# Reordering TensorE's instruction stream in both feed-forwards of a macaron block

**Profiler page.** One profiled execution on the slowest core, in us unless ns is written; L12 is line 12 of the kernel. 1 busy time (PEld: TensorE's weight loads), 2 busy tenths in 40 slices (PEclk: granted clock), 3 DMA queues, 4 the chain that ended last, 5 costly groups with the idle time before them and its releaser, 6 DMA issues.

```text
span 107.7 us, 2215 instructions; the slowest of 8 cores (107.1 to 107.7 us)
## 1 busy us (share of the span) xinstructions
PE 99.1 (92%) x810; PEld 53.3 (49%) x810; DVE 80.8 (75%) x198; ACT 73.6 (68%) x165; POOL 45.1 (42%) x95
## 2 busy tenths in 40 slices
PE   5999999999968798999899999999999999999970
PEld 2496767677632433333223323131633898686650
DVE  5985494887849979998999879967630688494761
ACT  3536545765483579999999988989988723537540
POOL 6593299905089999930101010100000022699920
PEclk9999999999999999999999999999999999999996
DMA  3530000000000000000000000000000000000002
GB/s 72 131 135 0 0 6 0 3 0 0 0 12 0 0 0 0 0 0 6 0 0 0 0 0 0 6 0 0 0 0 6 0 0 3 6 0 0 0 5 92
DMA packets 1018, 1.30 MB, mean 12 GB/s; under 512 B 112, under 2 KB 880, under 8 KB 1008
## 3 DMA queue, kind: packets, MB, share of 16 engines
q1 hardware_dynamic: 720, 0.92, 3.1%
q10 hardware_dynamic: 288, 0.25, 0.7%
HBM read 0.91 MB, written 0.26 MB: 11 GB/s over the span
## 4 chain that ended last, share of the span: by engine, by line
PE 65%; DVE 13%; ACT 10%; POOL 6%; issue 3%; DVEq 0%; POOLq 0%
PE ps L813 10%; PE ps L1100 9%; PE ps L1088 7%; DVE nmax L587 7%; PE ps L844 5%; PE ps L885 5%; ACT probs L782 4%; PE ps L891 4%; PE ps L834 4%; PE ps L1116 4%; PE ps L1066 4%; PE ps L1039 3%; PE ps L896 2%; PE ps L863 2%; ACT qkst L645 2%
## 5 line engine op out<-in xcount | busy, mean ns | idle before, releaser
L587 DVE TENSOR_REDUCE nmax<-ps 128x2 f32<-128x1024 f32 x32 | 37.5, 1218 | 4.0 <-PE ps L1066 3.9
L782 ACT ACTIVATE probs<-ps 128x512 f32<-128x512 f32 x62 | 32.6, 609 | 3.0 <-PE ps L1088 2.8
L813 PE MATMUL ps<-warm 128*128 128x128 bf16 (+1 forms) x176 | 24.8, 265 | 1.4 <-POOL warm L281 1.1
L1088 PE MATMUL ps<-qmst,qkst 64*128 64x512 bf16 x64 | 17.3, 381 | 0.5 <-ACT qmst L645 0.2
L813 PEld LDWEIGHTS ps<-warm 128*128 128x128 bf16 x176 | 13.7, 104 | 7.2 <-issue 4.3
L295 POOL TENSOR_TENSOR rstd<-var,minus_half 128x2 f32<-128x2 f32 x6 | 4.3, 724 | 23.2 <-DVE var L400 23.1
L1066 PE MATMUL ps<-qkst 64*128 64x512 bf16 x64 | 13.3, 382 | 0.8 <-DVE qkst L578 0.6
L1100 PE MATMUL ps<-probs,vst 128*32 128x512 f32 x96 | 12.8, 604 | 0.1
L1088 PEld LDWEIGHTS ps<-qmst,qkst 64*128 64x128 bf16 x64 | 4.9, 93 | 13.5 <-ACT probs L782 10.0
L1039 PE MATMUL ps<-ident_bf,tok 128*128 128x128 bf16 x96 | 8.1, 220 | 2.1 <-POOL tok L258 1.1
L1039 PEld LDWEIGHTS ps<-ident_bf,tok 128*128 128x128 bf16 x96 | 5.5, 97 | 8.6 <-ACT probs L782 5.3
(11 more groups left out here) (137 smaller groups left out, 171.7 us busy)
## 6 DMA issues: line engine op xcount, KB each, us to landing
larges<-large SPq DMA_DIRECT2D x1, 384.0 KB, 3.4
out<-x SPq DMA_DIRECT2D x2, 128.0 KB, 1.7
smalls<-small SPq DMA_DIRECT2D x1, 132.0 KB, 2.8
x<-x ACTq DMA_DIRECT2D x1, 128.0 KB, 2.8
x<-x SPq DMA_DIRECT2D x1, 128.0 KB, 2.5
smalls<-small ACTq DMA_DIRECT2D x1, 113.5 KB, 3.0
```

The costliest lines, as they stand in the source:

```text
L587: nc.vector.tensor_reduce(nmax[:, p, lt], ps[:, bank:bank + 2, :], AX_X, ALU.max, negate=True).then_inc(s("s_used"), 1)
L782: nc.scalar.activation(probs[:, of % SLOTS, S * at:S * at + S], ps[:, bank, :], ACT.Exp, scale=SCALE)\
L813: nc.tensor.matmul(ps[:, bank, 0:columns], warm[:, 0:P], warm[:, 0:columns], start=True, stop=True)
L1088: last = nc.tensor.matmul(ps[:, bank, :], qkst[rows, p, 1, P * at:P * at + P], qmst[rows, p, :], start=True, stop=True)
```

**Timings so far.**

- Time, median of 3 runs: 109.73 us (109.69 to 115.37)
- Profiled execution, its own time: 109.53 us
- Its span (slowest core, core 7): 107.7 us
- Spans of the eight cores: 107.1 to 107.7 us
- Mean granted TensorE clock, by core: 0.990 to 1.000
- PE busy: 99.1 us (92%), of it 24.8 in 176 fillers (line 813)
- DVE, ACT, POOL busy: 80.8, 73.6, 45.1 us
- PE's share of the chain that ended last: 65%

**Task.**

```python
def _coupling_net(h, w1, b1, w2, b2, w3, b3, w4, b4):
    h = _gelu(h @ w1 + b1)      # 128 -> 128
    h = _gelu(h @ w2 + b2)      # 128 -> 64
    h = _gelu(h @ w3 + b3)      # 64 -> 32
    return jax.nn.sigmoid(h @ w4 + b4)   # 32 -> 1
global_context = x.mean(axis=1, keepdims=True)
gf = _global_net(global_context, ...)    # two gelu layers, a sigmoid
out = x
for _ in range(3):
    tf = _coupling_net(out, ...)
    combined = 0.7 * gf + 0.3 * tf
    coupling = 0.1 + adaptive_range * (combined - 0.5) * 2.0
    out = out + coupling * _twist(out)   # permutes and negates channels
x = x + 0.5 * _L0_ffn_ref(_layernorm(x), ...)
x = x + _L0_attn_ref(_layernorm(x), ...)
x = x + 0.5 * _L0_ffn_ref(_layernorm(x), ...)
```

**Change tried.** TensorE's order and the filler counts change in both feed-forwards, and in the second one ScalarE's gelu of half 1's second layer is issued before the global network's tanh. In the later cycles the transposes of the next cycle's z of half 0 go one before and one behind layer 4 of half 1. No arithmetic is changed.

```diff
-EARLY_WARM, FIRST_WARM, START_WARM = (1, 3), (4, 3, 7), (6, 2, 5, 2, 4, 7)
-CYCLE_WARM = 8, 3, 2, 3, 7
+EARLY_WARM, FIRST_WARM, START_WARM = (1, 3), (3, 4), (6, 2, 5, 2, 5, 3)
+CYCLE_WARM = 11, 3, 3, 3, 5
@@ scalar, feed_forward(n)
                 gelu3(first, 0)
-                global3(n)
-                gelu2(first, 1)
+                if n:
+                    gelu2(first, 1)
+                    global3(n)
+                else:
+                    global3(n)
+                    gelu2(first, 1)
                 tanh(first, 0)
@@ tensor, first_cycle()
                 mean(0, 1)
+                keep_warm(FIRST_WARM[0], P)
                 turn_half(0, 0, 0)
                 product_z(0, 1)
                 pe.wait_ge(s("rest_in"), 16)
                 global1(0)
-                product_u(0, 0, 0)
                 layer2(0, 0)
                 turn_half(0, 0, 1)
                 global2(0)
-                product_u(0, 0, 1)
                 layer3(0, 0)
                 global3(0)
-                product_u(0, 1, 0)
+                product_u(0, 0, 0)
+                product_u(0, 0, 1)
                 layer2(0, 1)
                 layer4(0, 0)
-                keep_warm(FIRST_WARM[0], P)
+                keep_warm(FIRST_WARM[1], P)
                 layer3(0, 1)
+                product_u(0, 1, 0)
                 product_u(0, 1, 1)
-                keep_warm(FIRST_WARM[1], P)
+                turn_z(0, 1, 0, 0)
                 layer4(0, 1)
-                keep_warm(FIRST_WARM[2], P)
+                turn_z(0, 1, 0, 1)
@@ tensor, fourth_cycle()
                 mean(1, 0)
                 turn_half(1, 0, 0)
+                keep_warm(START_WARM[4], P)
                 mean(1, 1)
                 turn_half(1, 0, 1)
                 layer2(CYCLES, 0)
                 global1(1)
                 product_u(1, 0, 0)
+                product_u(1, 0, 1)
                 layer3(CYCLES, 0)
                 global2(1)
-                product_u(1, 0, 1)
                 layer2(CYCLES, 1)
                 global3(1)
                 layer4(CYCLES, 0)
+                layer3(CYCLES, 1)
                 product_u(1, 1, 0)
-                layer3(CYCLES, 1)
                 product_u(1, 1, 1)
-                keep_warm(START_WARM[4], P)
+                keep_warm(START_WARM[5], P)
                 layer4(CYCLES, 1)
-                keep_warm(START_WARM[5], P)
+                turn_half(1, 1, 0)
@@ tensor, feed_forward(n), cycles 1 and 2
-                    for k in range(HALF_T):
-                        turn_z(n, c, 0, k)
                     if it == 1:
                         center_qkv()
@@
                     layer3(it, 0)
+                    keep_warm(fill[2], P)
                     layer2(it, 1)
-                    keep_warm(fill[2], P)
                     layer4(it, 0)
                     keep_warm(fill[3], P)
                     layer3(it, 1)
                     keep_warm(fill[4], P)
+                    if c + 1 < CYCLES:
+                        turn_z(n, c + 1, 0, 0)
                     layer4(it, 1)
+                    if c + 1 < CYCLES:
+                        turn_z(n, c + 1, 0, 1)
```

**Forecast.** Each feed-forward was taken as bound by latency, with TensorE's program order deciding who goes first, not by any engine's throughput. Gains of 0.8, 0.5 and 0.2 sum to 1.5 us, taken as 1.2: 108.5 us, range 107.6 to 109.7.

**Outcome.** New time over old: 0.9866, so faster.

The changed kernel takes 108.34 us in the median of 4 runs (108.22 to 114.18), against 109.71 us before (109.58 to 115.37). The ratio is 0.9866, with a 95% interval of 0.9819 to 0.9912, so it is faster by about 1.3%. In the longest execution of either kernel one core alone took about 6 us more than most of its neighbours, and the ratio leaves such executions out.

The account below looks back on a forecast made before the run.

Parts of the forecast that it names:

- The start of the two feed-forwards: First cycles of both feed-forwards: a gain of 0.8 us in the first and net 0.5 us in the second.
- z turned late: First cycle of each feed-forward: transposing half 0's next z around half 1's last layer, without fillers, returns about 0.5 us.
- Order of u's products and of the gelus: First feed-forward: no u product before half 0's second layer, about 0.3 us; second: half 1's earlier second layer, about as much.
- The five new fillers: Second feed-forward, between half 0's transposes and the second mean: on a busy stretch they take about 0.3 us back.
- Later cycles: Half 1's own loop has no gap and sets the pace; 0.1 us gained per transition, 0.2 us in all.
- The discount: Whole kernel: the next wait, on VectorE or GpSimd, catches some of the 1.5 us gain, leaving 1.2.
- The way to the other side: First cycles without fillers: clock drops to 1.2 GHz for part of a feed-forward, products take up to twice as long, about 111 us.

**Why the prediction was right.**

The forecast was 108.5 us, and 108.34 us was measured. Its mechanism is the main cause: most of the gain is half 0's next z being transposed almost as soon as VectorE has it. But misses cancelled on the way. The start of the two feed-forwards gave 1.66 us and not 1.3, and nothing of the 0.3 taken off for a next wait was lost; the later cycles lost 0.30 us where a gain of 0.2 was counted. That is 0.66 us too little against 0.50 too much, so that the total came within 0.2 us is in part luck.

**Main cause: z turned late.** The prediction said that the transposes of half 0's next z ended 0.93 us after z was complete, because fillers and half 1's last layer stood ahead of them, and that 0.5 us of it would come back in each first cycle. In the changed kernel z is complete at 13.21 and turned at 13.70, 0.49 us later; in the second feed-forward 0.93 us became 0.46. With this part of the change alone, the stretch from half 0's first gelu to half 1's first gelu of the next cycle (the opening) lost 0.47 us in the first feed-forward and 0.36 in the second, and each step from cycle 1 to cycle 2 went from 4.43 to 4.32 us. Together that is 1.04 us of the two feed-forwards, and the kernel took 108.64 us in an execution with all clocks full, against 109.69 before. No other part is worth as much: the order of products and gelus gave 0.66 us alone, both together 0.17 more than their sum, and a filler group that the change moves cost 0.52, which leaves the 1.35 us that the two feed-forwards lost.

The Trainium skill, "Trainium Architecture — The Big Picture", section "Inside one NeuronCore", says that each engine has its own instruction stream and that they meet only through semaphores. The trace agrees: z was complete at 13.49 us and its transposes began at 14.03, while TensorE worked through half 1's last layer and seven fillers listed ahead of them.

**Order of u's products and of the gelus.** The prediction gave 0.3 us to a u product (0.49) that no longer stands ahead of half 0's second layer, and as much to half 1's earlier second layer in the second feed-forward. With the order changed alone, the openings lost 0.36 and 0.30 us, the latter with the price of five new fillers in it, and the kernel took 109.06 us. In the first feed-forward the rows show it: half 0's second layer starts 0.52 us after the start of its gelu (8.53 to 9.05) where it started 0.88 after it (8.31 to 9.19), which is the 0.36. In the second, half 1's second gelu starts 2.93 us after half 0's first one and not 3.54; how much of that is the gelus' order and how much the products' was not separated.

**The five new fillers: mis-sized.** The prediction charged 0.3 us for five fillers between half 0's transposes and the second mean, as work on a busy stretch. Taking them out of the changed kernel shortened the second feed-forward by only 0.08 us. The mean that they delay is hardly what the chain waits for: in the changed kernel it runs at 89.49 to 90.05, and the transposes behind it (89.91) need z, which is complete only at 89.86 anyway. The second opening lost 0.72 us where the prediction had 0.5, and these 0.22 us are the fillers' price that did not come; the turn there gave 0.36 and not 0.5, and the order made up for it. The first opening lost 0.94 where 0.8 was forecast, of which 0.11 come only with both parts together.

**Later cycles: a term left out.** The prediction read "half 1's own loop has no gap and sets the pace", and counted a gain of 0.2 us for the two transitions from cycle 1 to cycle 2. The earlier transposes alone did give that: 0.11 us each. What the sum left out is the filler group that the change moves in front of half 1's second layer, on the very loop that the prediction had called gapless. The second layer then started 0.70 us after the start of its gelu, not 0.52. Putting the group back behind that layer (two fillers, as before) made both later cycles of both feed-forwards 0.13 us faster each, 0.52 us in all, and the kernel took 107.61 us. The later cycles therefore lost 0.30 us in place of a gain of 0.2.

**The discount.** The prediction took 0.3 us off for a next wait on VectorE or GpSimd. No such loss shows: the stretch between the feed-forwards' marks stayed at 66.95 us before and 66.93 after, and with the filler group put back the feed-forwards gained 1.87 us, where the measured time showed 1.9 (ratio 0.9825 of 109.69). The discount stood in for a cost that the sum had left out, and so hid a part of it.

**The way to the other side.** The prediction named a fall of the clock as the strongest way to be slower, at 111 us. The changed kernel kept its granted clock (0.989 or more on every core in each of its four runs; one of them took 114.18 us all the same, by one core with a recorded 1.000). But with the transposes moved and their fillers gone, and the old order of products and gelus kept, cores had a low mean clock in 7 of 10 executions. In six of them, cores at 0.939 to 0.966 took up to 5.9 us more; in the seventh all eight cores were low and it took 127.96 us. The prediction put the fall about 2.5 us above its forecast; the median of that kernel's first six runs, 113.63 us, is 5.0 above its 108.64 us at full clock. So the price was too low by half, and the risk was real. Its reason is not what the traces show: the five cores traced in the fall leave the full clock between 91 and 93 us, ahead of the places where fillers were removed in that feed-forward (after 93 us). In the changed kernel two things stand against it, the five new fillers just ahead of the place of the fall and the new order of the products, and either has been enough so far: with the five fillers alone beside the moved transposes no core's mean clock was below 0.987 in 10 executions, and with the new order but without the fillers none in 4. Four executions are few, so for the order alone that is an indication only.

**What to carry to other kernels.**

In a chain of short dependent steps, look for results that lie finished while another engine's program has something else listed ahead of their consumer; the distance from the producer's end to the consumer's end, less the consumer's bare duration, is what reordering can return. Then check every filler group of a change against the loop that sets the pace: three fillers in the wrong place cost 0.13 us per cycle, five in a place where the chain waits anyway cost 0.08 us in all. And before removing fillers, run the variant several times on all cores: with the transposes moved alone, the time at full clock (108.64 us) and the median (113.63 us) were 5 us apart. Look at the durations of known products too, and not at the recorded clock alone: one core with a recorded 1.00 had layers of 0.70 us in place of 0.44.

**What the runs showed of the hardware.**

The granted clock fell to its lower level (1.2 GHz) on a TensorE that the profile shows busy for 2.00 of 2.00 us (the ends of products are modelled, so short gaps may hide in that). In the window ahead of the fall, 89 to 91 us, core 1 of the kernel with the moved transposes alone had 16 products and 1.55 us of weight loads, at full clock. The stretch consisted of short fp32 products, transposes and products of one column, without fillers. With five small fillers in that stretch, at a cost of 0.08 us, every core's mean clock read 0.987 or more in ten executions.

The fall is not a property of the program alone. In one execution of the kernel with the moved transposes two of eight cores had a low mean clock, in others three, all eight or none, although all run the same instructions. The kernel before has the same order of work in the second feed-forward up to the place of the fall and had a low clock in 2 of 29 executions, the kernel with the moved transposes in 7 of 10. The Trainium skill, "TensorE: Matmul & The Clock Gate", Part 1, "What's actually happening", says that the window over which activity is judged is free-running and does not reset when a kernel starts. That cores of one execution differ (two of eight low, six at 0.988 or more) agrees with that; no run here shows the window itself. That the second feed-forward's earlier arrival, by 0.58 us, is what moved the fall from rare to frequent is not shown: no run shifted this stretch in time without changing anything else.

A recorded clock of 1.00 does not show that TensorE runs at full speed. On one core the layer that takes 0.44 us took 0.70 at 11.36 us of the span, as it did on another core at a granted 0.50, while the record read 1.00 throughout; at 21.93 us it took 0.44 again. The opening of the first feed-forward took 11.74 us there in place of 7.06. What held that core back is open.
